# One-core attention and routed-expert block: new accumulator banks for values, q, k and denominators, and a shorter router normalisation

## The diff under test

Within the attention, values are computed into SIDE in place of W0, q into W0 and k into W1 (they were in W1 and W0), denominators into SIDE's neighbour (SIDE2), and the routed rows are transposed into W0 at the end of stage 4. The waits that guard these banks move with them. At the head, q and k of pair 1 go to SIDE and SIDE2, and the four maxima of pair 0 come ahead of the low halves. In the router, the RMS of a layer-normed row is taken from the row's variance: with v the variance and e = 1e-5, the combined scale is (v + e)^-1/2 (v/(v+e) + 1e-6)^-1/2 = (v + 1e-6 (v + e))^-1/2, so one power of two columns gives both scales, and the squares, their mean, the second power and one scaling pass are gone. At the end of the attention, the last pair's denominators are computed ahead of its attend, which has a bank of its own (W0), and VectorE divides the last two pairs while it reads them from their banks.

```diff
@@ -217,60 +213,45 @@
         for tile in range(TILES):
             last = nc.vector.bn_aggr(meanvar[:, tile, :], stats[:, tile, :])
         step(dve, last, "stats_step", STATS * g + 2)
-        nc.vector.tensor_scalar(varps[:, :], meanvar[:, :, 1], 1e-5, None, ALU.add).then_inc(s["stats_step"], 1)
-        nc.vector.tensor_scalar(negmean[:, :], meanvar[:, :, 0], -1.0, None, ALU.mult).then_inc(s["stats_step"], 1)
+        for kind in range(2):
+            nc.vector.tensor_scalar(negmean[:, kind, :], meanvar[:, :, 0], -1.0, None, ALU.mult
+                                    ).then_inc(s["stats_step"], 1)
+        step(dve, nc.vector.tensor_scalar(varps[:, 0, :], meanvar[:, :, 1], 1e-5, None, ALU.add),
+             "stats_step", STATS * g + 5)
+        nc.vector.scalar_tensor_tensor(out=varps[:, 1, :], in0=varps[:, 0, :], scalar=1e-6, in1=meanvar[:, :, 1],
+                                       op0=ALU.mult, op1=ALU.add).then_inc(s["stats_step"], 1)
     def inverse_std(pool, g):
+
         pool.wait_ge(s["stats_step"], STATS * g + STATS)
-        nc.gpsimd.tensor_tensor(rstd[:, :], varps[:, :], power[:, :], ALU.pow).then_inc(s["rstd_step"], 1)
+        nc.gpsimd.tensor_tensor(rstd[:, :, :], varps[:, :, :], power[:, :, :], ALU.pow).then_inc(s["rstd_step"], 1)
         pool.wait_ge(s["rstd_step"], g + 1)
-        nc.gpsimd.tensor_tensor(offset[:, :], negmean[:, :], rstd[:, :], ALU.mult).then_inc(s["rstd_ready"], 1)
+        nc.gpsimd.tensor_tensor(offset[:, :, :], negmean[:, :, :], rstd[:, :, :], ALU.mult
+                                ).then_inc(s["rstd_ready"], 1)
     def normalise(act, g, at):
         act.wait_ge(s["rstd_ready"], g + 1)
-        for tile in range(TILES):
-            nc.scalar.activation(xn[:, tile, :], x[:, bass.ds(at + tile, 1), :], ACT.Identity,
-                                 bias=offset[:, tile:tile + 1], scale=rstd[:, tile:tile + 1]).then_inc(s["xn_ready"], 1)
-
-    def squares(act, junk, src, dst, done, ready, g):
-        act.wait_ge(s[ready], TILES * g + TILES)
-        for tile in range(TILES):
-            nc.scalar.activation(junk[:, tile, :], src[:, tile, :], ACT.Square, accum_out=dst[:, tile:tile + 1]
-                                 ).then_inc(s[done], 1)
-
-    def squares_n(act, g):
-        squares(act, junk_n, xn, square, "square_ready", "xn_ready", g)
+        for kind, (out, done) in ((1, (xs, "xs_ready")), (0, (xn, "xn_ready"))):
+            for tile in range(TILES):
+                nc.scalar.activation(out[:, tile, :], x[:, bass.ds(at + tile, 1), :], ACT.Identity,
+                                     bias=offset[:, kind, tile:tile + 1], scale=rstd[:, kind, tile:tile + 1]
+                                     ).then_inc(s[done], 1)
     def scaled_rows(pool, g):
+        pool.wait_ge(s["xs_ready"], TILES * g + TILES)
+        nc.gpsimd.tensor_tensor(rows[:, :, 0:D], xs, across(scale_row[:, :], TILES), ALU.mult).then_inc(s["xr_ready"], 1)
+
+    def residual(pool, g, at):
+
         pool.wait_ge(s["xn_ready"], TILES * g + TILES)
-        nc.gpsimd.tensor_tensor(xs, xn, across(scale_row[:, :], TILES), ALU.mult).then_inc(s["xs_ready"], 1)
-
-    def residual(pool, g, at):
-
...
         nc.gpsimd.tensor_copy(rows[:, :, 2 * D:bl.WIDTH].rearrange("p t o -> p (t o)").bitcast(I32),
                               token[:, bass.ds(at, TILES)]).then_inc(s["base_ready"], 1)
         nc.gpsimd.tensor_tensor(rows[:, :, D:2 * D], x[:, bass.ds(at, TILES), :], xn, ALU.add
                                 ).then_inc(s["base_ready"], 1)
-    def mean_square(dve, g):
-        dve.wait_ge(s["square_ready"], TILES * g + TILES)
-        nc.vector.tensor_scalar(meansq[:, :], square[:, :], 1.0 / D, 1e-6, ALU.mult, ALU.add
-                                ).then_inc(s["meansq_ready"], 1)
-
-    def inverse_rms(pool, g):
-        pool.wait_ge(s["meansq_ready"], g + 1)
-        nc.gpsimd.tensor_tensor(rrms[:, :], meansq[:, :], power[:, :], ALU.pow).then_inc(s["rrms_ready"], 1)
-
-    def rms_norm(act, g):
-        act.wait_ge(s["xs_ready"], g + 1)
-        act.wait_ge(s["rrms_ready"], g + 1)
-        for tile in range(TILES):
-            nc.scalar.activation(rows[:, tile, 0:D], xs[:, tile, :], ACT.Copy, scale=rrms[:, tile:tile + 1]
-                                 ).then_inc(s["xr_ready"], 1)
-
     def transpose_rows(pe, bank, g):
-        pe.wait_ge(s["xr_ready"], TILES * g + TILES)
+        pe.wait_ge(s["xr_ready"], g + 1)
         for tile in range(TILES):
             mm = pe.transpose(bank[:, tile * P:(tile + 1) * P], rows[:, tile, 0:D], ident[:, :])
         mm.then_inc(s["xT_done"], 1)
...
@@ -404,7 +384,7 @@
-HEAD_MAXIMA = (1, 2, 0, 1)
+HEAD_MAXIMA = (1, 0, 1, 0)
 MAXIMA = (1, 3, 1, 0)
 LOGITS = (0, 2, 0, 2)
...
@@ -478,6 +458,10 @@
         def of_parity(b, p):
             return 4 * b + p // 2 + 1
+
+        def projected(w, head):
+
+            return (SIDE, SIDE2)["qk".index(w)] if head else (W0, W1)["qk".index(w)]
         def maxima_area(j, head):
             return area[HEAD_MAXIMA[j] if head else MAXIMA[j]]
@@ -565,8 +549,8 @@
                     mm = pe.transpose(W0[:, tile * P:(tile + 1) * P], xn[:, tile, :], ident[:, :])
                 mm.then_inc(s["xT_done"], 1)
-            def project(w, p):
-                out, cols = (W1 if w == "q" else W0), slice(p % 8 * P, p % 8 * P + P)
+            def project(w, p, head=False):
...
@@ -655,12 +639,12 @@
             project("k", 0)
             pe.wait_ge(s["hi_done"], 2)
             for j in range(4):
-                if j == 3:
-                    pe.wait_ge(s["max_done"], 1)
+                if j == 2:
+                    project("q", 1, head=True)
+                    project("k", 1, head=True)
+                if j >= 2:
+                    pe.wait_ge(s["max_done"], j - 1)
                 max_scores(0, j, head=True)
-            pe.wait_ge(s["lo_done"], 2)
-            project("q", 1)
-            project("k", 1)
             def batch(b, first=False, last=False):
                 def stage(i):
@@ -676,18 +660,14 @@
                     if follows:
                         pe.wait_ge(s["hi_done"], 16 * b + 2 * nxt + 2)
                         maxima(0)
-                    if not first and i % 2 == 0:
+                    if i % 2 == 0 and not (first and i == 0):
                         pe.wait_ge(s["den_copied"], 4 * b + i // 2)
-                    elif first and i == 1:
-                        pe.wait_ge(s["v_copied"], 4)
-                    elif i == 7 and not last:
-                        pe.wait_ge(s["v_copied"], 8 * b + 10)
-                    elif i == 5 and not first:
-                        pe.wait_ge(*routing.bank_read("rT", b - 1))
-                    elif first and i % 2 == 0 and i:
-                        pe.wait_ge(s["den_copied"], i // 2)
-                    elif not (first and i == 0):
-                        pe.wait_ge(s["exp_done"], 32 * b + 4 * i)
+                    if first and i == 0:
+                        pe.wait_ge(s["lo_done"], 4)
+                    elif last and i == 7:
+                        pe.wait_ge(s["exp_done"], 32 * b + 28)
+                    elif i != 6:
+                        pe.wait_ge(s["v_copied"], 8 * b + (3 + i if i < 6 else 10))
                     scores(i, 1, b)
                     if follows:
                         pe.wait_ge(s["lo_done"], 16 * b + 2 * nxt + 2)
@@ -713,6 +693,8 @@
                             out_project(W0, b - 1, lambda p: (s["scaled"], 4 * b - 3 + p // 2))
                         if i == 2:
                             transpose_out(W0, b - 1)
+                        if i == 4:
+                            routing.transpose_rows(pe, W0, b - 1)
                         if i == 5:
                             routing.centroid_products(pe, W0, rowT, b - 1)
                         if i == 7:
@@ -724,50 +706,43 @@
                         last_denominators(area[1][:, 0, :], [prob_sums[:, 0]])
                         pe.wait_ge(s["o_done"], 8 * b + 6)
                     if not (first and i == 0):
-                        attend(i - 1, b)
+                        attend(W1, i - 1, b)
+                    if i == 6 and not last:
+                        pe.wait_ge(s["xT_hi_done"], b + 2)
...
+                        pe.wait_ge(s["xT_lo_done"], b + 2)
+                    if not (i == 5 or last and i >= 6):
+                        pe.wait_ge(s["exp_done"], 32 * b + 4 * i + 4)
                     if first and i == 0:
                         pe.wait_ge(s["w_hi_rest"], 3)
                         pe.wait_ge(s["w_lo_rest"], 3)
-                        pe.wait_ge(s["exp_done"], 4)
-                        values(W0, 0, 0)
-                        values(W1, 1, 0)
-                        values(area[2][:, 0, :], 2, 0)
-                        values(area[2][:, 1, :], 3, 0)
-                        pe.wait_ge(s["v_copied"], 2)
-                    elif i == 0:
-                        values(W0, 3, 0)
```

(168 more changed lines are left out.)

4 lines of the change are left out of this document (removed).

## The computation

```python
def _layernorm(x, axis=-1, eps=1e-05):
    m = jnp.mean(x, axis=axis, keepdims=True)
    v = jnp.var(x, axis=axis, keepdims=True)
    return (x - m) / jnp.sqrt(v + eps)

def _L0_attn_ref(query, Wq, Wk, Wv, Wp, bp):
    q = jnp.einsum('bnd,hde->bhne', query, Wq) * scale      # scale = 1/8
    k = jnp.einsum('bmd,hde->bhme', query, Wk)
    v = jnp.einsum('bmd,hde->bhme', query, Wv)
    logits = jnp.einsum('bhne,bhme->bhnm', q, k)
    attn = jax.nn.softmax(logits, axis=-1)
    out = jnp.einsum('bhnm,bhme->bnhe', attn, v)
    out = jnp.swapaxes(out, -1, -2).reshape(B, N, E * H)
    return jnp.dot(out, Wp) + bp

def _rms_norm(x, scale, eps=1e-06):
    mean_sq = jnp.mean(x.astype(jnp.float32) ** 2, axis=-1, keepdims=True)
    s = scale.astype(jnp.float32) * jax.lax.rsqrt(mean_sq + eps)
    return x * s.astype(x.dtype)

def _L0_ffn_ref(x, scale, centroids, up_w, down_w):
    xn = _rms_norm(x, scale)
    ids = jnp.argmin(_dist2(xn, centroids), axis=-1)        # nearest of 8 centroids
    for e in range(N_EXPERTS):
        h = jnp.einsum('bsd,dh->bsh', xn, up_w[e])
        a, g = jnp.split(h, 2, axis=-1)
        y = jnp.einsum('bsh,hd->bsd', a * jax.nn.silu(g), down_w[e])
        out = jnp.where((ids == e)[..., None], y, out)
    return out + x

x = x + _L0_attn_ref(_layernorm(x), Wq, Wk, Wv, Wp, bp)
x = x + _L0_ffn_ref(_layernorm(x), scale, centroids, up_w, down_w)
```

## The kernel as it stood

| | |
|---|---|
| time, median of 3 runs | 1028.17 us (1026.53 to 1028.74) |
| profiled execution's own time | 1029.71 us |
| its span | 1027.9 us |
| mean granted TensorE clock | 0.971 of full speed |
| TensorE matmul busy | 933.6 us (91%) |
| VectorE busy | 632.0 us (61%) |
| ScalarE busy | 507.9 us (49%) |
| GpSimd busy | 674.9 us (66%) |

### One profiled run, no edit

The page is one execution under the profiler, slowest core; times in us unless marked ns, Lnnn a source line. Parts: engine busy times, 40 slices in busy tenths (PEclk is TensorE's granted clock), DMA queues, the critical chain, the costliest instruction groups (busy, mean ns, idle before and its releaser), DMA issues. The chain is left out here.

```text
span 1027.9 us, 16533 instructions
## 1 busy us (share of the span) xinstructions
PE 933.6 (91%) x5284; PEld 540.1 (53%) x5285; DVE 632.0 (61%) x1045; ACT 507.9 (49%) x854; POOL 674.9 (66%) x425
## 2 busy tenths in 40 slices
PE   4999999999999999899989999999999998923996
PEld 3655545555555545555555555555555555312885
DVE  5675547665667746774867476765667466433664
ACT  3545536554465537544654466543654465241442
POOL 3666667768486858675867768684867586634665
PEclk9999999999999999999999999999999999965998
DMA  3411101101000100010001100010101000153331
GB/s 72 106 32 22 23 22 22 22 22 42 21 21 21 42 21 22 12 31 20 21 21 29 35 21 21 21 42 21 21 21 43 1 23 22 42 174 101 100 104 37
DMA packets 68960, 39.08 MB, mean 38 GB/s; under 512 B 40241, under 2 KB 57781, under 8 KB 68928
## 3 DMA queue, kind: packets, MB, share of 16 engines
q1 hardware_dynamic: 61984, 31.31, 12.9%
q0 software_dynamic: 2816, 6.32, 1.8%
q10 hardware_dynamic: 4128, 1.05, 0.6%
HBM read 29.45 MB, written 9.19 MB: 38 GB/s over the span
## 5 line engine op out<-in xcount | busy, mean ns | idle before, releaser
L1067 POOL TENSOR_TENSOR prob_sums<-prob_sums,probs 128x1024 f32<-128x1024 f32 x127 | 301.4, 2373 | 12.0
L1063 POOL TENSOR_TENSOR prob_sums<-probs 128x1024 f32<-128x1024 f32 x64 | 152.4, 2381 | 238.5 <-ACT probs L820 226.3
L820 ACT ACTIVATE probs<-logits 128x1024 f32<-128x1024 f32 x256 | 262.5, 1026 | 89.5 <-PE logits L603 66.8
L931 DVE TENSOR_REDUCE negmax<-logits 128x2 fp32r<-128x1024 f32 x193 | 231.4, 1213 | 54.5 <-PE logits L586 52.8
L614 PE MATMUL W<-probs,V 128*64 128x512 f32 x1024 | 233.8, 598 | 0.7 <-ACT out_T L825 0.7
L614 PEld LDWEIGHTS W<-probs,V 128*64 128x64 f32 x1024 | 67.9, 136 | 126.5 <-issue 119.6
L936 DVE COPY V<-W 128x512 f32<-128x512 f32 x55 | 37.8, 688 | 150.9 <-PE W L578 150.9
L597 PE MATMUL logits<-q_hi,k_hi 64*128 64x512 f32 x512 | 111.3, 430 | 13.6 <-DVE rowT_lo L284 13.4
L825 ACT ACTIVATE out_T<-W 128x512 f32<-128x512 f32 x64 | 38.3, 598 | 167.2 <-PE W L614 167.2
L603 PE MATMUL logits<-shift,one_row 64*128 64x512 f32 x512 | 102.9, 397 | 3.8 <-DMA shift<-negmax 3.8
L597 PE MATMUL logits<-q_hi,k_lo 64*128 64x512 f32 x512 | 102.8, 397 | 0.0
(11 more groups left out here) (223 smaller groups left out, 1458.2 us busy)
## 6 DMA issues: line engine op xcount, KB each, us to landing
rden_rows<-rden_rows_dram SPq DMA_DIRECT2D x62, 256.0 KB, 4.0
rest<-sorted_rows_dram SPq DMA_DIRECT2D x40, 64.5 KB, 1.9
xb<-sorted_rows_dram SPq DMA_DIRECT2D x40, 64.0 KB, 1.9
sorted_rows_dram<-filling SPq DMA_DIRECT2D x16, 128.5 KB, 4.2
x_all<-in_x SPq DMA_DIRECT2D x8, 256.0 KB, 4.0
shift<-negmax SPq DMA_DIRECT2D x128, 2.0 KB, 2.0
up_raw<-in_up_w SPq DMA_DIRECT2D x1, 2048.0 KB, 9.7
den<-den_rows SPq DMA_DIRECT2D x124, 2.0 KB
```

The costliest lines, as they stand in the source:

```text
L820: nc.scalar.activation(probs[:, p % 2, :, u, :], logits_area(u)[:, :, :], ACT.Exp, scale=0.125).then_inc(s["exp_done"], 1)
L931: nc.vector.tensor_reduce(negmax[:, p % 2, :, j], maxima_area(j, head)[:, :, :], AX.X, ALU.max, negate=True).then_inc(s["max_done"], 1)
L1063: nc.gpsimd.tensor_tensor(total, probs[:, p % 2, :, 0, :], probs[:, p % 2, :, 1, :], ALU.add).then_inc(s["sums_step"], 1)
L1067: nc.gpsimd.tensor_tensor(total, total, probs[:, p % 2, :, u, :], ALU.add).then_inc(s["sums_step"], 1)
```

## Measured

The changed kernel takes 992.15 us, the median of four executions (987.73 to 995.47), beside 1028.45 us for the kernel before on the same occasions (1026.53 to 1031.39).

What follows compares the result with a forecast made beforehand. TensorE was taken to bound the eight attention batches, with only 3.8 us per batch to win. Of 28.2 us of waits, 24 us plus 2 us behind the attention gave about 26 us won: 1002.5 us, range 996 to 1013.

Steps and rivals of the forecast that it cites:

- What bounds the kernel: Eight attention batches: TensorE works 109.23 of 113 us, so only the 3.8 us it stands still can be won per batch.
- the size of a late start: Attention batches: named TensorE waits of 13.4 + 9.2 + 5.6 = 28.2 us lie on its path; 24 us are won.
- q away from the attend's bank: Attention stages: q in W0 avoids the attend-copy wait (5.6 us); about half a microsecond per batch stays in stage 5.
- a way to a slower kernel: Four stages per batch: W0's waits, now ahead of q, come late by 1 us more than won; about 1035 us; slower 0.03.
- The router behind the attention: Last batch's router: transposes start at about 910.7 instead of 912.77, 2 us earlier, with normalise still from 907.10.
- The head: Kernel's head: maxima ahead of the low halves may bring 1 us, as much being lost in handovers at the end.
- The last pair's attend: End of the attention: the last attend no longer waits for the copy ahead of it, a gain already counted.

## Looking back

### Why the prediction was right in direction and too small

**What won the time.** Two of the bank moves carry nearly all of the 36.3 us. The values in a score bank, alone on the kernel before, took 15.6 us off (1029.53 to 1013.94 us). The routed rows, put back alone into a score bank that the next stage needs, cost the changed kernel 15.8 us (992.15 to 1007.93 us; 14 us by the ratios to the kernel before on each occasion). Together that is some 30 us of the 36.3 us. The parts need not add up, since each shifts the waits of the others. What follows the attention gave 3.2 us in the traces. No run took the end of the attention, the head or the move of the denominators by themselves.

**What bounds the kernel: right.** TensorE was taken as the bound of the batches, with 3.8 us of standing still in each. With the same matmuls a batch fell from 109.6 to 105.0 us, and VectorE, ScalarE and GpSimd stayed at 72.4, 57.3 and 76.2 us of work in it.

**The failed step: the size of a late start.** The prediction added up TensorE's named waits (13.4 us for the low half of the routed rows, 9.2 us for the value copies, 5.6 us for the copy of the attend's output), took 24 us of these 28.2 us as won, and said that only the 3.8 us in which TensorE stands still could be won in a batch. A batch became 4.6 us shorter: 2.3 us came from idle time, and 2.3 us from the "busy" time of the same matmuls, a term that the sum did not have. A product is shown 0.40 us long while the next one can start 0.23 us behind it, so the first 0.17 us of each late start count as busy, and the product behind a late one comes 0.1 us late again (0.33 us). In 38 of the 62 stages with projections the first product of k started 0.40 to 0.42 us behind the last of q with no wait printed. With the values alone moved out of the bank that k needs, all of these starts fell to 0.23 to 0.24 us, and the kernel took 15.6 us less where the wait for the value copies was named with 9.2 us. The wait for the rows, printed as 1.92 us, was 2.08 us from start to start, 14.6 us in seven batches instead of 13.4. The Trainium skill, on its page "TensorE: Matmul & The Clock Gate", section "Step-by-step: what each phase is for", says why matmuls in a row follow each other faster than one alone takes: the drain of one matmul overlaps the fill of the next. The trace agrees, with 0.40 us shown for a product and 0.23 us from start to start.

**A second cost of the wait for the rows, not in the sum: the clock.** In two of the six middle batches before, the wait of 1.92 us for the rows was followed by about 1.2 us of work and then by some 3 us at half of the clock. The stretch around it in the kernel before, busy time by microsecond (clock in the third column from the right):

```profile
195.00:196.00 1.00, 0.90 (x8) 0.76 (x10) 0.05 (x1) 0.00 (x0) 0.00 (x0) 1.00 0.00 0
196.00:197.00 1.00, 1.00 (x10) 0.82 (x8) 0.33 (x1) 0.66 (x1) 0.00 (x0) 0.65 0.00 0
197.00:198.00 1.00, 1.00 (x8) 0.82 (x6) 0.89 (x1) 0.37 (x1) 0.55 (x1) 0.50 0.00 0
198.00:199.00 1.00, 1.00 (x8) 0.73 (x8) 0.20 (x1) 0.63 (x1) 1.00 (x1) 0.50 0.00 0
199.00:200.00 1.00, 1.00 (x8) 0.87 (x6) 1.00 (x1) 0.40 (x1) 0.92 (x2) 0.64 0.00 0
```

A batch with such a stretch took 110.9 to 111.0 us in place of 109.6 to 109.7, 1.3 us more. The changed kernel has none in its six middle batches. With the rows put back alone, and their wait with them (2.01 us), three of the six have such a stretch again. So about 2.6 us of the profiled execution before went with the wait; how often the clock falls in the other executions no trace shows.

**q away from the attend's bank: no gain.** The prediction kept about 0.5 us of wait in stage 5, 4 us in all, out of 5.6, and named the wait for the router's distances only as a way to a slower kernel. That wait came, 1.3 us a batch and 9.0 us in all, and none for the attend's copy was left: with no values in stage 5 q now stands right behind the attend, and VectorE has not yet read the distances out of W0. So, less the new wait, 19.2 us of the named 28.2 us were won and not 24 us. With q and k swapped back alone the kernel took 990.50 us against 992.15, no difference that can be measured. The slower kernel of that forecast did not follow, since the waits of the other stages on that bank (output projection, places) stayed at nothing.

**The router behind the attention: right in size, wrong in worth.** The last batch's first transposes were to come 2 us earlier and came 1.7 us earlier; the forecast kept the start of the normalise, but the single power over twice the columns ahead of it took 1.67 us in place of 1.05 us. But the shorter row scale alone on the kernel before won nothing (ratio 1.0023). Its worth is in what it makes possible: with the old row scale back in the changed kernel the kernel took 1003.32 us, 11.2 us more (9 us by the ratios), since TensorE then waits 1.7 us in each of seven batches for rows that it transposes ahead of the attend. The prediction took the two parts as independent.

**The head: wrong.** The head was to bring 1 us. The low halves now stand behind all four maxima, TensorE waits 3.3 us for the first of them, and the product that ends the first score block (with the row maxima) starts at 24.42 us in place of 23.84, 0.6 us later. Behind that wait the clock is at half from 23.6 us on for some 3 us, where the kernel before ran at full clock. The last pair's attend did lose its 0.7 us wait.

### What to carry to other kernels

On an engine whose instructions overlap, measure a late start from start to start against the undisturbed pace, in every place where the same sequence recurs, and not by the waits that a profile names: the named waits are only those that outlast the time shown for the instruction ahead. When a buffer is moved to one with a later reader, list who reads the new one, too; a move that trades one reader for another can be worth nothing. And try the parts alone in both directions, since a shorter side chain that wins nothing by itself can be what lets another part work.

### What the runs showed of the hardware

- TensorE's clock fell to half (from 2.4 to 1.2 GHz) for about 3 us shortly behind some waits of 1.6 to 2.2 us, in the middle of dense work. Four of the traces have a wait of 1.9 to 2.0 us for the routed rows in each of seven batches: the kernel before, the shorter row scale alone, the values alone, and the changed kernel with the rows put back. Behind 12 of these 28 waits the clock fell. With the old row scale in the changed kernel it stayed full behind six waits of 1.70 us and fell behind one of 1.79 and one of 1.61 us, both in the last batch. In the changed kernel it stayed full behind the waits of 1.34 us, and behind single ones of 1.75 and 2.48 us too. So the length of the wait does not settle it, and which waits are followed by a fall these traces do not tell.
- The page "TensorE: Matmul & The Clock Gate" of the Trainium skill, section "A second HAM failure mode: psum-queue depth-cycling", tells of a kernel in which frequent short idle times between groups of matmuls make the clock swing between its two levels. The trace before agrees in kind, with a mean clock of 0.98 in two of its six middle batches.
- GpSimd's power over 8 columns took 1.67 us and over 4 columns 1.05 us, so one over both sets of columns is shorter than two.
